# Attention probabilities: fp16 halves written before the transpose, and the transpose moved from TensorE to a DMA

### Which function is being tuned?

```python
q, k, v = (xn @ dequant(codes, scales) for ...)      # 32 / 8 / 8 heads of 128
q, k = rope(q), rope(k)
scores = einsum('bhqd,bhkd->bhqk', q, k) * scale + causal_mask
attn = softmax(scores, axis=-1)
out = einsum('bhqk,bhkd->bhqd', attn, v)
s = out.reshape(b, s, NH * HD) @ dequant(o_codes, o_scales)
g = silu(gelu(xn @ inter_w + inter_b) @ output_w + output_b)
return x + s * g
```

### What does the change do?

ScalarE now divides all four heads by their sums and writes the result as fp16 (`prob_hi`), with the queries still on the partitions. VectorE writes the remainder as fp16 (`prob_lo`), in two instructions a head. For each pair of heads one DMA on SyncE's queue (`transpose_prob`) transposes the 12 blocks of 128 x 128 of both halves from `prob16` to `pT16`, 384 KB, and `attend` waits for it. TensorE's transposes, GpSimd's `normalise` and the evacuations from `ps_t` are gone. VectorE multiplies the inverse sums by `P_SCALE` in an extra small instruction. `tanh_y` shares the memory of `prob`, in the feed-forward part. The order of the work on each engine changes as shown; GpSimd's calls of `normalise` are dropped without a replacement, and ScalarE's first one became `prob_hi(g + 1, 0, 0)`.

```diff
--- before.py
+++ after.py
@@ -117,14 +117,14 @@
         negmax = sb("negmax", [P, HPG, 2], F32)
         rowsum = sb("rowsum", [P, HPG, 2], F32)
         rowinv = sb("rowinv", [P, HPG, 2], F32)
-        pT_hi = sb("pT_hi", [P, HPG, 384], F16)
-        pT_lo = sb("pT_lo", [P, HPG, 384], F16)
+        prob16 = sb("prob16", [P, 2, 2, 2, 384], F16)
+        pT16 = sb("pT16", [P, 2, 2, 2, 384], F16)
         aT_hi = sb("aT_hi", [P, 2, HPG, S], F16)
         aT_lo = sb("aT_lo", [P, 2, HPG, S], F16)
         h_full = sb("h_full", [P, 2, 512], F32)
         hT_hi = sb("hT_hi", [P, 2, 4, S], F16)
         hT_lo = sb("hT_lo", [P, 2, 4, S], F16)
-        tanh_y = sb("tanh_y", [P, 2, 512], F32)
+        tanh_y = prob[:, :, :].rearrange("p h n -> p (h n)")[:, 0:1024].rearrange("p (s n) -> p s n", n=512)
         const = sb("const", [P, 1536], F32)
         ident = const[:, 0:128]
         mask = const[:, 128:512]
...
@@ -317,6 +315,15 @@
                 sp.dma_start(rope_sin[0:64, t.p, :], part[64:128, t.p, :]).then_inc(swap_landed[t.p], 16)
                 sp.dma_start(rope_sin[64:128, t.p, :], part[0:64, t.p, :]).then_inc(swap_landed[t.p], 16)
 
+            def transpose_prob(g, b, p):
+                sp.wait_ge(p_lo_done, 16 * g + 4 * b + 2 * p + 2)
+                sp.sem_inc(sp_tick)
+                sp.wait_ge(pv_done, 8 * g + 2 * b + p - 1 + A_PV)
+                sp.sem_inc(sp_tick)
+                sp.dma_start_transpose(pT16[:, p, :, :, :].rearrange("p s h (j n) -> p (s h j) n", n=P),
+                                       prob16[:, p, :, :, :].rearrange("p s h n -> p (s h n)")
+                                       ).then_inc(pT_landed[p], 16)
+
             load_k_scale(0)
             load_q_scale(0)
             for j in range(NC):
@@ -337,9 +344,15 @@
                 else:
                     load_k_scale(g + 1)
                 for b in range(UNITS):
+                    if b == 0:
+                        transpose_prob(g, 0, 0)
                     for i, t in enumerate(unit_tiles(g, b, last)):
+                        if i == 1:
+                            transpose_prob(g, b, 1)
                         if t and t.swaps is not None:
                             swap(t)
+                        if b > 0 and i == 0:
+                            transpose_prob(g, b, 0)
                         if not last:
                             for j in LOADS.get((b, i), ()):
                                 load_chunk(g + 1, j)
@@ -401,16 +414,6 @@
                     hi, lo = qT_hi[:, t.b % 2, hs, :], qT_lo[:, t.b % 2, hs, :]
                 pool.wait_ge(rope_hi, t.rot + 1)
                 nc.gpsimd.tensor_tensor(lo, rot[:, t.p, :], hi, ALU.subtract).then_inc(rope_lo, 1)
-
-            def normalise(g, b):
-                pool.wait_ge(inv_done, 8 * g + 2 * b + 1)
-                pool.sem_inc(pool_tick)
-                for h in (0, 1):
-                    nc.gpsimd.tensor_scalar(prob[:, h, 0:128], prob[:, h, 0:128], rowinv[:, h, 0:1], P_SCALE,
-                                            ALU.mult, ALU.mult)
-                    nc.gpsimd.tensor_scalar(prob[:, h, 128:384], prob[:, h, 128:384], rowinv[:, h, 1:2], P_SCALE,
-                                            ALU.mult, ALU.mult).then_inc(prob_done[0], 1)
-
 
             def normalise_tokens(t):
                 pool.wait_ge(ln_step, SHIFT_STEP[t // 4])
...
@@ -575,19 +572,15 @@
                 nc.scalar.activation(v_hi[:, 4 * m:4 * m + 4, :], ps_proj[m][:, :], ACT.Copy, scale=V_EVAC
                                      ).then_inc(v_hi_done, 1)
 
-            def pT_split_hi(g, b, h):
-                act.wait_ge(pT_done, 16 * g + 4 * b + h + 1 + A_PT)
-                act.wait_ge(pv_done, 8 * g + 2 * b + h // 2 - 1 + A_PV)
-                nc.scalar.activation(pT_hi[:, h, :], ps_t[h % 2][:, 0:384], ACT.Copy, scale=1.0 if h < 2 else P_SCALE
-                                     ).then_inc(pT_hi_done, 1)
-
-
-            def normalise(g, b, heads=(2, 3)):
-                act.wait_ge(inv_done, 8 * g + 2 * b + 2)
-                for h in heads:
-                    nc.scalar.activation(prob[:, h, 0:128], prob[:, h, 0:128], ACT.Copy, scale=rowinv[:, h, 0:1])
-                    nc.scalar.activation(prob[:, h, 128:384], prob[:, h, 128:384], ACT.Copy, scale=rowinv[:, h, 1:2]
-                                         ).then_inc(prob_done[1], 1)
+            def prob_hi(g, b, p):
+                act.wait_ge(inv_done, 8 * g + 2 * b + p + 1)
+                act.wait_ge(pv_done, 8 * g + 2 * b + p - 1 + A_PV)
+                for i in range(2):
+                    h = 2 * p + i
+                    nc.scalar.activation(prob16[:, p, 0, i, 0:128], prob[:, h, 0:128], ACT.Copy,
+                                         scale=rowinv[:, h, 0:1])
+                    nc.scalar.activation(prob16[:, p, 0, i, 128:384], prob[:, h, 128:384], ACT.Copy,
+                                         scale=rowinv[:, h, 1:2]).then_inc(p_hi_done, 1)
 
             def aT_split_hi(g, b, p):
                 act.wait_ge(pv_done, 8 * g + 2 * b + p + 1 + A_PV)
...
@@ -707,13 +700,9 @@
 
             def group(g, last):
                 ta, tb = unit_tiles(g, 0, last)
-                pT_split_hi(g, 0, 0)
-                normalise(g, 0, (3,))
-                pT_split_hi(g, 0, 1)
+                prob_hi(g, 0, 1)
                 rot_hi(q_tile(g, 1, 0))
                 split_hi_b(g, (0,))
-                pT_split_hi(g, 0, 2)
-                pT_split_hi(g, 0, 3)
                 split_hi_b(g, (1,))
                 first_partial(tb)
                 aT_split_hi(g, 0, 0)
@@ -741,18 +730,15 @@
                     exps(g, b, 3)
                     if b == 3 and last:
                         split_hi_w1(0, (2, 3))
-                    pT_split_hi(g, b, 0)
-                    pT_split_hi(g, b, 1)
+                    prob_hi(g, b, 0)
                     next_chunks(g, b, last, 0)
                     if tb:
                         first_partial(tb)
-                    normalise(g, b)
+                    prob_hi(g, b, 1)
                     if prev_b:
                         rot_hi(prev_b)
                     next_chunks(g, b, last, 1)
                     aT_split_hi(g, b, 0)
-                    pT_split_hi(g, b, 2)
-                    pT_split_hi(g, b, 3)
                     next_chunks(g, b, last, 2)
                 if last:
                     aT_split_hi(g, 3, 1)
@@ -774,7 +760,7 @@
                     exps(g + 1, 0, 2)
                     exps(g + 1, 0, 3)
                     first_partial(te)
-                    normalise(g + 1, 0, (2,))
+                    prob_hi(g + 1, 0, 0)
 
             with act.Fori(0, GROUPS - 1) as g:
                 group(g, False)
...
@@ -897,8 +883,6 @@
                 e = 16 * g + 4 * b + h
                 dve.wait_ge(score_done, e + 1)
                 dve.sem_inc(dve_tick)
-                dve.wait_ge(pT_done, e - 3 + A_PT)
-                dve.sem_inc(dve_tick)
                 nc.vector.tensor_tensor_reduce(prob[:, h, 0:128], ps_s[h % 2][:, 0:128], mask[:, 0:128], -SCORE_SCALE,
                                                3.0e38, ALU.add, ALU.min, negmax[:, h, 0:1])
                 nc.vector.tensor_tensor_reduce(prob[:, h, 128:384], ps_s[h % 2][:, 128:384], mask[:, 128:384],
@@ -907,18 +891,22 @@
 
 
             def inverse_sums(g, b, p):
+                own = slice(2 * p, 2 * p + 2)
                 dve.wait_ge(exp_done, 16 * g + 4 * b + 2 * p + 2)
-                nc.vector.reciprocal(rowinv[:, 2 * p:2 * p + 2, :], rowsum[:, 2 * p:2 * p + 2, :]).then_inc(inv_done, 1)
-
-            def pT_split_lo(g, b, h):
-                dve.wait_ge(pT_hi_done, 16 * g + 4 * b + h + 1)
-                if h < 2:
-                    nc.vector.tensor_tensor(pT_lo[:, h, :], ps_t[h % 2][:, 0:384], pT_hi[:, h, :], ALU.subtract
-                                            ).then_inc(pT_lo_done, 1)
-                else:
-                    nc.vector.scalar_tensor_tensor(out=pT_lo[:, h, :], in0=ps_t[h % 2][:, 0:384], scalar=P_SCALE,
-                                                   in1=pT_hi[:, h, :], op0=ALU.mult, op1=ALU.subtract
-                                                   ).then_inc(pT_lo_done, 1)
+                nc.vector.reciprocal(rowinv[:, own, :], rowsum[:, own, :]).then_inc(inv_step, 1)
+                dve.wait_ge(inv_step, 8 * g + 2 * b + p + 1)
+                nc.vector.tensor_scalar(rowinv[:, own, :], rowinv[:, own, :], P_SCALE, None, ALU.mult
+                                        ).then_inc(inv_done, 1)
+
+            def prob_lo(g, b, p):
+                for i in range(2):
+                    h = 2 * p + i
+                    dve.wait_ge(p_hi_done, 16 * g + 4 * b + h + 1)
+                    for st, c in ((0, slice(0, 128)), (1, slice(128, 384))):
+                        last = nc.vector.scalar_tensor_tensor(
```

(71 more changed lines are left out.)

### Where does the old version spend its time?

How to read it: one execution, slowest core, us unless ns; L and a number is a source line. 1 busy time by engine, 2 the same in 40 slices (tenths; PEclk the granted TensorE clock), 3 DMA queues, 4 the chain that set the end, 5 groups by cost and what they waited for, 6 DMA issues and landing times.

```text
span 828.1 us, 18576 instructions
## 1 busy us (share of the span) xinstructions
PE 737.4 (89%) x5408; PEld 475.1 (57%) x5408; DVE 625.1 (75%) x1542; ACT 514.3 (62%) x1373; POOL 476.3 (58%) x461
## 2 busy tenths in 40 slices
PE   3769988998899799979987998799888999999996
PEld 3445565556456555655564556455655666666663
DVE  6778878987898698979878997898797534333366
ACT  4467746875586568467746874687478644545442
POOL 4788777876867677867777676867786000000000
PEclk9989999999999999999999999999999999999999
DMA  9304320422242023304330422142012111111002
GB/s 329 103 14 112 88 84 20 135 59 67 71 109 74 28 76 114 89 1 110 86 84 1 140 64 76 39 140 63 27 27 78 52 51 51 52 52 51 0 26 77
DMA packets 32569, 60.47 MB, mean 73 GB/s; under 512 B 6528, under 2 KB 6656, under 8 KB 31488
## 3 DMA queue, kind: packets, MB, share of 16 engines
q1 hardware_dynamic: 32368, 59.81, 25.0%
q10 hardware_dynamic: 144, 0.07, 0.0%
HBM read 43.08 MB, written 2.10 MB: 55 GB/s over the span
## 4 chain that ended last, share of the span: by engine, by line
PE 31%; issue 22%; DVE 19%; POOL 13%; ACT 13%; DVEq 1%; DMA 1%; ACTq 0%; POOLq 0%; SPq 0%
DVE part L869 6%; PE ps_proj L1150 4%; PE ps_proj L1152 3%; PE ps_proj L1151 3%; POOL rot L392 3%; POOL b_stage L369 3%; DVE rope_sin L877 2%; ACT prob L558 2%; POOL rot L387 2%; ACT part L550 2%; PE ps_proj L1177 2%; POOL qT_lo L403 2%; ACT prob L556 2%; PE ps_o L1377 2%; PE ps_pv L1379 2%
## 5 line engine op out<-in xcount | busy, mean ns | idle before, releaser
L869 DVE SCALAR_TENSOR_TENSOR part<-ps_proj,q_scale,part 128x256 f32<-128x256 f32 x384 | 162.3, 477 | 23.0 <-ACT part L550 21.3
L1177 PE MATMUL ps_proj<-xnT_hi,wa_hi 128*128 128x256 f16 x512 | 126.1, 279 | 27.8 <-DVE part L869 13.0
L1178 PE MATMUL ps_proj<-xnT_lo,wa_hi 128*128 128x256 f16 x512 | 125.2, 277 | 0.0
L387 POOL TENSOR_TENSOR rot<-part,const 128x512 f32<-128x512 f32 x80 | 114.7, 1438 | 7.8 <-DVE part L869 6.0
L392 POOL TENSOR_TENSOR rot<-rot,rope_sin 128x512 f32<-128x512 f32 x80 | 103.8, 1297 | 19.6 <-DVE rope_sin L877 15.8
L403 POOL TENSOR_TENSOR qT_lo<-rot,qT_hi 128x512 f16<-128x512 f32 x64 | 75.9, 1187 | 52.6 <-ACT qT_hi L569 52.6
L1250 PE MATMUL ps_o<-wb_hi,aT_hi 128*128 128x512 f16 x252 | 95.9, 381 | 5.6 <-DVE aT_lo L926 2.1
L569 ACT ACTIVATE qT_hi<-rot 128x512 f16<-128x512 f32 x64 | 40.3, 629 | 90.3 <-POOL rot L392 90.0
L1252 PE MATMUL ps_o<-wb_hi,aT_lo 128*128 128x512 f16 x252 | 95.5, 379 | 0.0
L1251 PE MATMUL ps_o<-wb_lo,aT_hi 128*128 128x512 f16 x252 | 95.5, 379 | 0.0
L1177 PEld LDWEIGHTS ps_proj<-xnT_hi,wa_hi 128*128 128x128 f16 x512 | 50.8, 99 | 59.9 <-DVE part L869 32.1
(11 more groups left out here) (131 smaller groups left out, 2106.6 us busy)
## 6 DMA issues: line engine op xcount, KB each, us to landing
code_ring<-codes SPq DMA_DIRECT2D x80, 256.0 KB, 3.7
rope_sin<-part SPq DMA_DIRECT2D x112, 128.0 KB, 2.3
scale_buf<-scales SPq DMA_DIRECT2D x40, 256.0 KB, 4.2
a_stage<-w SPq DMA_DIRECT2D x4, 1024.0 KB, 4.8
b_stage<-w SPq DMA_DIRECT2D x4, 1024.0 KB, 4.9
xres<-x SPq DMA_DIRECT2D x4, 512.0 KB, 5.5
out<-xres SPq DMA_DIRECT2D x8, 256.0 KB, 2.0
const<-consts SPq DMA_DIRECT2D x1, 704.0 KB, 8.0
```

The lines of the kernel that those rows point to most:

```text
L387: nc.gpsimd.tensor_tensor(rot[:, t.p, :], part[:, t.p, :], cos_t, ALU.mult).then_inc(cos_done, 1)
L869: nc.vector.scalar_tensor_tensor(out=part[:, t.p, c], in0=ps_proj[k % 2][:, c], scalar=scale, in1=part[:, t.p, c], op0=ALU.mult, op1=ALU.a ...
L1177: nc.tensor.matmul(ps_proj[k % 2][:, o], w, xnT_hi[:, k, c], start=True, stop=False)
L1178: last = nc.tensor.matmul(ps_proj[k % 2][:, o], w, xnT_lo[:, k, c], start=False, stop=True)
```

### How fast was the old version?

| | |
|---|---|
| Time, median of 3 (lowest to highest) | 830.95 us (830.37 to 831.07) |
| Span of the profiled execution | 828.1 us |
| TensorE (PE) busy | 737.4 us, 89% |
| TensorE weight loads (PEld) busy | 475.1 us, 57% |
| VectorE (DVE) busy | 625.1 us, 75% |
| ScalarE (ACT) busy | 514.3 us, 62% |
| GpSimd (POOL) busy | 476.3 us, 58% |
| DMA, mean rate | 60.47 MB, 73 GB/s |

### What was expected?

The prediction took TensorE as setting the pace, VectorE close behind; 15.1 us of work plus a 4.6 to 7 us DMA wait per unit gave plus 48 to 125 us. It took plus 55: 885 us, range 822 to 1010.

### Did it help?

Slower: a run takes 24.5% more time than it did.

The changed kernel takes 1033.39 us (median of four, 1032.33 to 1035.72) against 830.96 us. The ratio is 1.2446, with a 95% interval of 1.2428 to 1.2465: 202 us slower.

A forecast was written before the change was run, and what follows sets the result against it.

The forecast's parts named there:

- the stall that the forecast rested on: TensorE before a unit's first attend, waiting for the transposing DMA: 4.6 to 7 us per unit.
- VectorE's term: VectorE's low halves: its work rises, as each head's low half takes two instructions instead of one; no size given.
- The latency of the transpose: Transposing DMA before attend: 384 KB estimated to land in 7 us, against 4.6 for a plain copy.
- The tail it feared: Single DMA queue becomes the bound: 15 us per transpose, 64 in a row 960 us, kernel over 1,150.
- The sum of the terms: Per unit, 15.1 us of TensorE work plus the DMA wait gives 19.7 to 22.1 against 18.2: plus 48 to 125 us.
- the best case: Transfer lands like a plain copy, exponentials start earlier and waits shrink: half of the 52 us left, about 808 us.
- the far one: Transposing DMA at several times a plain copy's time, 15 us each on the single queue: kernel over 1,150 us.
- 52 us less: TensorE's transposes removed: 1.6 us of its work per unit, 52 us over 32 units.

### Why was the prediction wrong?

It forecast slower, at 885 us with a range of 822 to 1010, and the kernel took 1033 us. The direction was right, and in the main by luck: the stall that the forecast rested on was 16 us, and the engine that cost the time had no price in it. The size was missed by about 148 us.

**The main cause is VectorE.** The change has VectorE compute the low halves of the probabilities from SBUF: two instructions a head, 256 in all, 149 us of busy time, in front of the partial sums and accumulations that TensorE waits for. With these instructions left out the kernel took 877 us, 156 of the 202 us lost. Before, the low half was one instruction a head out of PSUM, of about 540 ns, 64 us in all. With the small scaling instruction left out too it took 869 us, and with VectorE no longer waiting for ScalarE's high halves at that place 837 us. Removed in this order, the three steps on VectorE give 156, 8 and 32 us, 197 of 202. These kernels leave out all low halves, also the 64 us that the kernel before has, so this is the price of VectorE's whole part in the step and not of the added work alone.

**The step that failed is VectorE's term.** The prediction said in one clause that VectorE's work rises, as a head's low half takes two instructions instead of one, gave it no price, and even counted the stall as time in which VectorE runs ahead. The trace before showed it busy 77 of 90 us in the attention, close behind TensorE. Its busy time rose by 107 us, and TensorE then waited 180 us for its partial sums and accumulations, against 14 us for the sums before.

**Part of that time is one engine shutting out another.** The new instructions take all their tensors from SBUF. A low half over 256 columns took 744 ns on average, and the longest instruction of either width 1517; reading one operand from PSUM instead, the 256 columns took 472 ns, no instruction took over 478, and the kernel took 977 us, 56 us less. The Trainium skill, page "SBUF — State Buffer", section "Who interferes with whom", says that a DVE instruction with two SBUF inputs contends with a GpSimd instruction that reads SBUF, and that whichever came first makes the other wait to its end. The low halves have two such inputs, and the traces here agree: four of their instructions took 3.41 us beside two GpSimd instructions, and the long ones vanished with one input in PSUM. The small scaling instruction has one tensor input, on four numbers a partition, and took 169 ns at best and up to 1257, in one place ending 0.02 us after the GpSimd instruction that had begun just ahead of it. A row that the prediction could have read showed long and short instructions of one shape before the change, for the rope product on VectorE, all in SBUF (shortest, median and longest, in ns):

```profile
L877 DVE TENSOR_TENSOR rope_sin<-rope_sin,const x56: 675/968/1676, 27.1 to 633.4; 128x512 f32<-128x512 f32 x56
```

**The place matters, but does not cure it.** With the same low halves moved behind the accumulation and the next partial sums the kernel took 986 us, 48 us less. TensorE's waits for VectorE's sums and accumulations fell from 180 to 100 us, and those for the transposing DMA rose from 16 to 84 us.

**The latency of the transpose was mis-sized.** The prediction put all its weight there: a wait of 4.6 to 7 us a unit for 384 KB, 147 to 224 us over the 32 units; the 7 us stood on no row. The transfers do go in small pieces, as it held: packets under 512 bytes rose from 6528 to 106880. But each landed in 3.7 us (the longest in 6.2), and TensorE waited 15.8 us for them in all, as it mostly stood waiting for VectorE meanwhile; where those waits shrank, with the low halves moved, the waits for the DMA grew. With that wait alone taken away the kernel still took 1016 us. The tail it feared, 15 us a transfer and one queue as the bound, did not come: 64 transfers at 3.7 us are 237 us of the 1033. The sum of the terms, plus 48 to 125 us, follows from them; the best case of half of 52 us saved is 805 us, not the 808 given, and both that case and the far one of over 1,150 us lay outside the range.

**A term was missing: the clock.** The added waits let the granted TensorE clock fall to half, the 1.2 GHz level. Its mean was 0.879 instead of 0.988, about 250 us at half clock instead of 20 (twice the shortfall of the mean, times the span). That is why TensorE was busy 45 us more with the transposes gone, where the prediction counted 52 us less: after a wait of 2.67 us for the accumulation, output projections were issued 0.43 us apart instead of 0.22, at a granted clock of 0.52. With extra products ahead of the waits the mean was 0.948, and the kernel took 1007 us, 26 us less in spite of the added work. The Trainium skill, page "TensorE: Matmul & The Clock Gate", section "What's actually happening", has the same two levels, half when idle and full when busy, which these traces bear out. The low clock enlarges waits that it did not cause: with the low halves gone the mean was 0.957 without any extra products.

**The gain was real work off TensorE, but it bought nothing.** The 58.5 us of transposes did leave TensorE. In the kernel with VectorE rid of the whole step, which also leaves out VectorE work that the kernel before has, the time was still 837 us, not under 831: TensorE was busy 705.0 us instead of 737.4, and the difference went into waits, with 38 us for partial sums instead of 14, and 27 us for the DMA.

**What stays open.** How much the low halves cost as VectorE's work ahead of the sums, and how much as a link ahead of the DMA, no run separates: leaving them out removes both. How the 156 us of the low halves divide between work, place, blocking and clock can't be added up from the separate runs (56 for blocking, 48 for place, 26 for clock), since each changes the others. Low halves that read PSUM and stand later as well were not tried.

### What carries over to other kernels?

Price every engine that the change gives work to, not only the one that it relieves: where the second engine is nearly as busy and the first waits for its results in order, added work there can cost more than itself. Here 107 us more of VectorE's time went with 202 us more of the kernel's. When data moves from PSUM to SBUF, look at which other engine reads SBUF at that time, and take the duration of an instruction from a row with the same kind of operands. The share of an item in the chain that ended last is not what its removal gives, in either direction: the DMA had 6% of the chain, 60 us, and gave 18; the low halves had 10%, 103 us, and gave 156.

### What was not expected of the hardware?

- A transposing DMA from SBUF to SBUF, 12 blocks of 128x128 fp16 (384 KB) in one issue, landed in 3.7 us (median and minimum; the longest 6.2), about as fast as a plain load of 256 KB (3.4 in the same trace, 3.7 in the kernel before). Its issue occupied SyncE's queue for 1.44 us, against 0.34 to 0.78 us for single plain copies around it.
- One VectorE instruction on 128x4 numbers took between 169 and 1257 ns; one of 1.25 us ended 0.02 us after the GpSimd instruction that had begun just ahead of it.
